# Attention by pairs of heads, with the score matmuls split over two row groups of the array

### What does this kernel compute?

```python
def _attention(q_in, k_in, v_in):
    s = jnp.einsum('bhid,bhjd->bhij', q, k) * SCALE
    p = jax.nn.softmax(s, axis=-1)
    return _merge_heads(jnp.einsum('bhij,bhjd->bhid', p, v))
...
q_in = x @ Wq + _lora(x, ...)                    # x: layer-normed, (8, 224, 512)
out = _attention(q_in, k_in, v_in)               # keys 0..745 of ctx (8, 750, 384)
out_ipa = _attention(q_in, ipa_k, ipa_v)         # keys 746..749
x = x + (out + out_ipa) @ Wo + bo + _lora(...)
...                                              # then a top-2 mixture of 8 experts
```

### What was edited?

The unit of work is now a pair of heads s for one query tile q (u = 2s + q), 16 units a batch. The score matmuls of head 0 use partitions 0 to 63 of Q and K, those of head 1 partitions 64 to 127, and the two alternate, each into banks of its own; Q has no zero halves any more. A unit's scores are computed in one stretch, when both exponentials of the unit before are done. The 4 IPA scores of both heads get one small exponential, with a maximum, a shift and a sum on VectorE. A turn takes four 125-column pieces of one query tile; the values of both heads of a pair are computed together every second unit. The groups are spread anew over the units.

```diff
             def exponentials(...)
-                for i, (a, e) in enumerate(((2, KH), (0, 2))):
-                    last = nc.scalar.activation(prob[:, k % 2, q, :, a:e], ps_s[:, q, :, a:e], ACT.Exp,
-                                                bias=nmax[:, k % 2, q, i:i + 1], accum_out=sums[:, k % 2, q, i:i + 1])
-                last.then_inc(exp_done, 1)
+                nc.scalar.activation(prob[:, u % 2, a, :, 2:KH], ps_s[:, a, :, 2:KH], ACT.Exp,
+                                     bias=nmax[:, u % 2, 0, a:a + 1], accum_out=sums[:, u % 2, 0, a:a + 1]).then_inc(exp_done, 1)
...
+            def ipa_exponentials(b, u):
+                act.wait_ge(ishift_ready, unit_no(b, u) + 1)
+                nc.scalar.activation(iexp[:, u % 2], ishift[:, u % 2], ACT.Exp).then_inc(iexp_done, 1)
...
             # ScalarE, one unit
+                    if more:
+                        ipa_exponentials(*nxt)
+                    if u % 2:
+                        high(b, at[0][:1])
+                    if more:
+                        for a in range(2):
+                            exponentials(*nxt, a)
+                    high(b, at[0][1:] if u % 2 else at[0])
+                    turned_part(b, u, 0)
+                    high(b, at[1])
+                    turned_part(b, u, 1)
...
             # VectorE
+            def maxima(b, u):
+                dve.wait_ge(scores_ready, unit_no(b, u) + 1)
+                nc.vector.tensor_reduce(nmax[:, i, 1], ps_s[:, :, :, 0:2], AX.XY, ALU.max, negate=True).then_inc(imax_ready, 1)
+                nc.vector.tensor_reduce(nmax[:, i, 0, 0:1], ps_s[:, 0, :, 2:KH], AX.XY, ALU.max, negate=True).then_inc(max_ready, 1)
+                dve.wait_ge(imax_ready, unit_no(b, u) + 1)
+                nc.vector.tensor_tensor(ishift[:, i], ps_s[:, :, :, 0:2],
+                                        nmax[:, i, 1].rearrange(...).to_broadcast((TQ, 2, 2, 2)), ALU.add).then_inc(ishift_ready, 1)
+                nc.vector.tensor_reduce(nmax[:, i, 0, 1:2], ps_s[:, 1, :, 2:KH], AX.XY, ALU.max, negate=True).then_inc(max_ready, 1)
+                dve.wait_ge(iexp_done, unit_no(b, u) + 1)
+                nc.vector.tensor_reduce(sums[:, i, 1], iexp[:, i], AX.XY, ALU.add).then_inc(isum_ready, 1)
...
             # TensorE
             def score(...)
-                    pe.wait_ge(exp_done, scores_unit(b, k, q) - 1)
+                    pe.wait_ge(exp_done, 2 * unit_no(b, u))
                 for h in range(2):
-                    for i, (a, m) in enumerate(passes):
-                        mm = nc.tensor.matmul(ps_s[:, q, h, 0:KHP], Q[:, s % 2, a, k % 2, q * TQ:(q + 1) * TQ], K[:, s % 2, m, h, :],
-                                              start=(i == 0), stop=(i == 2))
+                    for i, (x, m) in enumerate(passes):
+                        for a in range(2):
+                            r = slice(a * DH, (a + 1) * DH)
+                            mm = nc.tensor.matmul(ps_s[:, a, h, 0:KHP], Q[r, s % 2, x, q * TQ:(q + 1) * TQ], K[r, s % 2, m, h, :],
+                                                  start=(i == 0), stop=(i == 2))
...
             # TensorE, one unit
+                for u in range(UNITS):
+                    at, more, nxt = slot(b, u, last)
+                    if more:
+                        score(*nxt)
+                    if u % 2 == 0 and u > 0:
+                        values(b, u // 2 - 1)
+                    project(b, at[0])
+                    turn(b, u, 0)
+                    project(b, at[1])
+                    turn(b, u, 1)
+                    project(b, at[2])
+                    turn(b, u, 2)
+                    project(b, at[3])
```

More of the change, by code:

```diff
@@ L46 @@
 PAIRS = HEADS // 2
+UNITS = PAIRS * QT
 XC, CC = D // P, CD // P
@@ L319, in batch_schedule, with take @@
 def batch_schedule():
-    prep = [("ctx", c) for c in range(KCN)] + [("x", q) for q in range(QT)]
-    pair = lambda s: [("k", s, 0), ("k", s, 1), ("q", s)]
+    ctx = [("ctx", c) for c in range(KCN)]
+    xs = [("x", q) for q in range(QT)]
+    keys = lambda s: [("k", s, 0), ("k", s, 1)]
+    query = lambda s: [("q", s)]
     values = lambda g: [("v", g, c) for c in range(KCN)]
[L326 to L337, removed]
+    v0 = values(0)
+    own = ctx + v0[:1] + keys(0) + xs + query(0) + v0[1:] + keys(1)
+    order = []
+    def take(items):
+        order.extend(items)
+        return [(len(order) - len(items) + i, what) for i, what in enumerate(items)]
+    prologue = take(own)
+    slots = []
+    for s in range(PAIRS - 2):
+        v = values(s // 2 + 1)[s % 2 * 3:s % 2 * 3 + 3]
+        slots.append([[], take(query(s + 1)), take(v[:1]), []])
+        slots.append([take(v[1:]), take(keys(s + 2)[:1]), take(keys(s + 2)[1:]), []])
+    last_query = take(query(PAIRS - 1))
+    assert len(order) == GROUPS
+    p = prologue
+    ahead = [[[], p[0:2], p[2:4], []],
+             [p[4:6], p[6:7], p[7:8], p[8:9]],
+             [[], p[9:11], p[11:12], p[12:14]],
+             [p[14:16], p[16:17], p[17:18], p[18:19]]]
+    slots += [[[], last_query, [], []], [[], [], [], []], [[], [], [], []], [[], [], [], []]]
+    ahead = [[[], [], [], []]] * (UNITS - 4) + ahead
+    return prologue, slots, ahead, {what: n for n, what in enumerate(order)}
 def attend(nc, dram, const):
@@ L357, in attend @@
         K = sb("K", [P, 2, 2, 2, KHP], F32R)
-        Q = sb("Q", [P, 2, 2, 2, N], F32R)
+        Q = sb("Q", [P, 2, 2, N], F32R)
         V = sb("V", [KC, 2, KCN, VH, 2 * DH], F32R)
         vipa = sb("vipa_rows", [2, 2, VH * 2 * DH])
[L361 to L365, removed]
+        prob = sb("prob", [TQ, 2, 2, 2, KHP])
+        pT = [sb(f"pT_{p}", [KC, 2 * KCN, N], F32R) for p in "hl"]
+        nmax = sb("nmax", [TQ, 2, 2, 2])
+        ishift = sb("ipa_shifted", [TQ, 2, 2, 2, 2])
+        iexp = sb("ipa_exp", [TQ, 2, 2, 2, 2])
+        sums = sb("sums", [TQ, 2, 2, 2])
+        rsum = sb("rsum", [TQ, 2, 2, 2])
         one = sb("one", [2, 1])
@@ L368, in attend @@
         low_o = sb("low_o", [DH, 2, N])
[L369 to L370 removed]
+        oT = sb("oT", [DH, 2, 2, N])
+        ps_s = psum("ps_s", [TQ, 2, 2, 512])
         ps_t = psum("ps_t", [P, 512])
@@ L388, in attend @@
         scores_ready = sem("scores_ready")
+        imax_ready = sem("imax_ready")
+        ishift_ready = sem("ishift_ready")
+        iexp_done = sem("iexp_done")
+        isum_ready = sem("isum_ready")
         max_ready = sem("max_ready")
@@ L406, in group_no, with unit_no, slot @@
             return b * GROUPS + (n + GROUPS * ahead)
[L408 to L420, removed]
+        def unit_no(b, u):
+            return b * UNITS + u
+        def slot(b, u, last):
+            more = u + 1 < UNITS or not last
+            nxt = (b, u + 1) if u + 1 < UNITS else (b + 1, 0)
+            ahead = [[], [], [], []] if last else aheads[u]
+            return [([(n, w, 0) for n, w in now] + [(n, w, 1) for n, w in then]) for now, then in zip(slots[u], ahead)], more, nxt
+        start_groups = [(n, w, 0) for n, w in prologue]
         def each_batch(engine, first, body):
@@ L451, in store @@
             def store(b, s):
[L453 to L456, removed]
+                sp.wait_ge(out_done, b * PAIRS + (s + 2))
+                dst = dram["oT"][s * P:(s + 1) * P].rearrange("(h d) b n -> d h b n", d=DH)
+                dst = dst[:, :, b, :] if isinstance(b, int) else dst[:, :, bass.ds(b, 1), :].rearrange("d h o n -> d h (o n)")
+                sp.dma_start(dst, oT[:, s % 2]).then_inc(out_stored[s % 2], 16)
             def first():
@@ L465, in first @@
                 sp.wait_ge(cleared, 2)
-                slots = dram["slots"].rearrange("(p s) (h d) -> p (s h) d", p=P, h=2)
-                sp.dma_start(slots, zero[:].rearrange("p (o d) -> p o d", o=1).to_broadcast((P, ROOM * STEP // P * 2, D // 2))).then_inc(zeroed, 16)
+                rows = dram["slots"].rearrange("(p s) (h d) -> p (s h) d", p=P, h=2)
+                sp.dma_start(rows, zero[:].rearrange("p (o d) -> p o d", o=1).to_broadcast((P, ROOM * STEP // P * 2, D // 2))).then_inc(zeroed, 16)
             def body(b, last):
@@ L509, in vipa_rows, with normalise, shared @@
                                         one[:].rearrange("p (o u) -> p o u", o=1).to_broadcast((2, 2, VH * 2 * DH)), ALU.mult).then_inc(vipa_used, 1)
[L511 to L519, removed]
+            def normalise(b, u):
+                i = u % 2
+                pool.wait_ge(rsum_ready, unit_no(b, u) + 1)
+                nc.gpsimd.tensor_tensor(prob[:, i, :, :, 0:2], iexp[:, i],
+                                        rsum[:, i, 1].rearrange("p (a o u) -> p a o u", o=1, u=1).to_broadcast((TQ, 2, 2, 2)), ALU.mult)
+                for a in range(2):
+                    p = prob[:, i, a, :, 2:KH]
+                    last = nc.gpsimd.tensor_scalar(p, p, rsum[:, i, 0, a:a + 1], 1.0, ALU.mult, ALU.mult)
+                last.then_inc(prob_ready, 1)
+            def shared(b, groups):
+                for n, what, ahead in groups:
```

(216 more changed lines are left out.)

25 lines of the change are left out of this document (6 added, 19 removed).

### What does the profiler show before the change?

The page is one execution under the profiler, slowest core; times in us unless marked ns, Lnnn a source line. Parts: engine busy times, 40 slices in busy tenths (PEclk is TensorE's granted clock), DMA queues, the critical chain, the costliest instruction groups (busy, mean ns, idle before and its releaser), DMA issues. The chain is left out here.

```text
span 2028.8 us, 33905 instructions
## 1 busy us (share of the span) xinstructions
PE 1749.2 (86%) x11205; PEld 1600.4 (79%) x11206; DVE 1050.9 (52%) x2294; ACT 878.5 (43%) x2315; POOL 678.9 (33%) x809
## 2 busy tenths in 40 slices
PE   4289999999999999999999999879608899999980
PEld 3189899899899899999999999857507788888770
DVE  2556766766766766766766767565511122111114
ACT  2246656656656656656656656532301122121110
POOL 1123223223223223223223323212166665336506
PEclk9589999999999999999999999989759999999995
DMA  6561001001001001001001000077245332233119
GB/s 195 164 234 40 8 7 40 8 9 38 9 10 39 6 13 36 6 13 36 6 17 32 6 8 8 8 231 216 64 150 204 138 134 80 91 130 134 37 42 290
DMA packets 79927, 149.06 MB, mean 73 GB/s; under 512 B 8368, under 2 KB 45888, under 8 KB 79728
## 3 DMA queue, kind: packets, MB, share of 16 engines
q1 hardware_dynamic: 67168, 103.44, 15.6%
q0 software_dynamic: 10688, 43.00, 6.1%
q10 hardware_dynamic: 1904, 0.56, 0.1%
HBM read 97.17 MB, written 46.14 MB: 71 GB/s over the span
## 5 line engine op out<-in xcount | busy, mean ns | idle before, releaser
L575 ACT ACTIVATE prob<-ps_s,nmax 112x746 f32<-112x746 f32 (+1 forms) x512 | 291.7, 581 | 228.4 <-DVE nmax L657 228.4
L767 PE MATMUL ps_s<-K,Q 128*112 128x376 f32 x1536 | 300.4, 344 | 16.6 <-DVE Q L647 15.9
L515 POOL TENSOR_TENSOR prob<-prob,rsum 112x4 f32<-112x4 f32 x256 | 51.7, 202 | 746.4 <-DVE rsum L662 746.4
L1563 PE MATMUL ps_h<-w,x_slotsT 128*128 128x512 f32 x1152 | 274.8, 397 | 12.4 <-POOL w L1464 10.5
L675 DVE TENSOR_TENSOR pT_l<-ps_t,pT_h 125x448 fp32r<-125x448 f32 x384 | 239.7, 624 | 80.1 <-ACT pT_h L586 69.3
L767 PEld LDWEIGHTS ps_s<-K,Q 128*112 128x112 f32 x1536 | 258.2, 178 | 27.2 <-issue 23.8
L657 DVE TENSOR_REDUCE nmax<-ps_s 112x1 f32<-112x746 f32 (+1 forms) x512 | 251.9, 541 | 26.0 <-PE ps_s L767 24.6
L1563 PEld LDWEIGHTS ps_h<-w,x_slotsT 128*128 128x128 f32 x1152 | 217.5, 191 | 58.0 <-issue 11.2
L780 PE MATMUL ps_t<-ident,prob 112*125 112x112 f32 x1536 | 232.5, 274 | 28.5 <-DVE pT_l L675 16.6
L780 PEld LDWEIGHTS ps_t<-ident,prob 112*125 112x125 f32 x1536 | 210.3, 190 | 38.4 <-DVE pT_l L675 21.8
L516 POOL TENSOR_SCALAR prob<-prob,rsum 112x746 f32<-112x746 f32 x256 | 230.3, 900 | 0.0
(11 more groups left out here) (202 smaller groups left out, 3219.5 us busy)
## 6 DMA issues: line engine op xcount, KB each, us to landing
stage<-in_L_ffn_c_fc POOLq DMA_DIRECT2D x6, 3072.0 KB, 11.4
slots_scratch<-zero SPq DMA_DIRECT2D x1, 15104.0 KB, 48.4
stage<-in_L_ffn_c_proj POOLq DMA_DIRECT2D x6, 1536.0 KB, 7.4
x_slots<-slots_scratch SPq DMA_DIRECT2D x34, 256.0 KB, 2.7
slots_scratch<-y SPq DMA_DIRECT2D x32, 256.0 KB, 2.1
oT_scratch<-oT SPq DMA_DIRECT2D x64, 112.0 KB, 1.7
o_raw<-oT_scratch SPq DMA_DIRECT2D x8, 896.0 KB, 8.7
stage<-in_L_ffn_c_fc SPq DMA_DIRECT2D x2, 3072.0 KB, 11.9
```

What stands on the lines that cost most here:

```text
L575: last = nc.scalar.activation(prob[:, k % 2, q, :, a:e], ps_s[:, q, :, a:e], ACT.Exp, bias=nmax[:, k % 2, q, i:i + 1], accum_out=sums[:, k ...
L767: mm = nc.tensor.matmul(ps_s[:, q, h, 0:KHP], Q[:, s % 2, a, k % 2, q * TQ:(q + 1) * TQ], K[:, s % 2, m, h, :], start=(i == 0), stop=(i == 2))
L1563: mm = nc.tensor.matmul(ps_h[:, j], xT[:, a, c], W1[buf][:, m, c, j * 512:(j + 1) * 512], start=(n == 0), stop=(n == 3 * XC - 1))
```

### What were the times without the change?

| | |
|---|---|
| median of 3 runs | 2031.05 us (2029.64 to 2036.3) |
| span of the profiled execution | 2028.8 us |
| TensorE matmul busy | 1749.2 us (86%) |
| VectorE busy | 1050.9 us (52%) |
| ScalarE busy | 878.5 us (43%) |
| GpSimd busy | 678.9 us (33%) |

### What was predicted before the run?

TensorE was taken to set attention's pace, busy 142.75 of 150 us. Sum: 2031 - 115 (shorter queue) + 50 (waits) = 1966 us, 8 times in 10 between 1915 and 2045 us; slower by over 0.3%: 0.18.

### Faster or slower?

New time over old: 1.0094, so slower.

The changed kernel takes 2051.39 us (median of 4 runs, 2048.32 to 2052.23) against 2031.01 us before (median of 4): ratio 1.0094, 95% interval 1.0074 to 1.0113. It is slower by 20 us, where 1966 us was forecast. The profiled execution has a span of 2049.9 us. Attention, from its first transpose of the context to its last value matmul, takes 1250.5 us against 1230.1; what follows it takes 709 us in both, so the difference lies in attention.

What follows compares the result with a forecast made beforehand.

Steps and rivals of the forecast that it cites:

- The overlap: Attention's score matmuls: two 64-row groups working at the same time shorten TensorE's queue by 0.9 us a unit, 115 us in all.
- the bound of the prediction: Score matmuls of a unit: six paired steps of 0.18 us for twelve, about 1.1 us less, at most 141 us.
- I charge 0.4 us a unit, 50 us: Second turn of a unit: ready at about 6.3 us, TensorE's own work at 5.5 to 5.8; 50 us given back.
- one chain in one kind of unit: From a unit's scores through maxima, IPA steps, exponentials and turned part to the second turn, at about 6.3 us.
- The way to the other side: Row groups do not overlap, scores stay 2.3 us, second-turn wait adds 0.4 to 0.5 us a unit: about 2060 us.

### Why was the prediction wrong?

The forecast was 1966 us: 115 us less on TensorE's queue by the overlap of the row groups, 50 us given back in waits. The kernel took 2051.39 us, 20 us more than before.

**The overlap: the mechanism right, the size somewhat high.** Twelve score matmuls took 1.28 us instead of 2.29, 1.0 us less a unit, where the bound of the prediction was 1.1. The two switches between 128 and 64 rows took back about 0.25 us, so the net gain is about 0.76 us a unit, 97 us, where 0.9 and 115 us were forecast. The Trainium skill says in TensorEngine Tiling (Array Packing), Key Properties, that tiles work independently and that a change of the tiling mode drains the engine. The trace agrees on both, with 1.28 for 2.29 us and with 0.25 us a unit for the two switches, measured against the same order with 128 rows. With the scores put back to 128 rows and all else left new, the kernel took 2164.26 us, 113 us more than the changed one. That this is so near the forecast 115 is in part luck: by the traces 92 us of it are TensorE's own work, 16 us are shorter idle time, which the prediction's term did not hold, and the rest lies before and behind.

**The step that failed: "I charge 0.4 us a unit, 50 us" for the new order.** The new order alone (everything new but the 64-row scores), with 128-row scores, is 133 us slower than the kernel before. This is the main cause of the outcome: 133 us lost by the order, 113 us won by the overlap, 20 us slower. The traces divide the 133 us, from the first transpose of probabilities to the last value matmul:

- TensorE's idle time grew by 81 us, from 57 to 138. Its waits for the turned parts (the high part and the rest of the transposed probabilities, which ScalarE and VectorE write out of PSUM) grew by 84 us, 16.6 to 100.6, and other waits shrank a little.
- The same matmuls, as many of them, occupy TensorE for 44 us more. The prediction put this at nothing. The clock stood at half for 75 us instead of 14, which costs at most half of the difference, 31 us; my estimate from the matmuls at either clock is 21 us. Much of the rest goes with more starts of a new group: at full clock a key matmul holds the queue for 0.190 us instead of 0.179.
- Some 10 us lie before and behind that stretch, 8 of them in a later start. (The profiled spans, 2163.4 and 2028.8 us, differ by 135.)

In the changed kernel itself the idle time grew by 65 us, where the charge was 50, and TensorE's own work shrank by only 49 us, where 115 us were forecast. So the larger miss is in the work, 66 us: the 44 above, and some 23 by which the overlap saved less of it (92) than forecast (115). The smaller is in the waits.

**Why the order costs so much.** Before, the scores of a tile, the values of one head and a projection lay in turn between the three turns of an iteration, as these rows of the trace before show:

```profile
645.06 0.59 PE L780 MATMUL ps_t<-ident,prob 112*125 112x112 f32 x4
645.41 0.36 PE L751 MATMUL ps_g<-wv_h,ctxT_h 128*125 128x256 f32 x1
...
646.56 0.27 PE L791 MATMUL ps_o<-pT_h,V 125*128 125x224 f32 x1
...
647.90 0.59 PE L780 MATMUL ps_t<-ident,prob 112*125 112x112 f32 x4
648.26 0.36 PE L751 MATMUL ps_g<-wv_h,ctxT_h 128*125 128x256 f32 x1
...
650.96 0.59 PE L780 MATMUL ps_t<-ident,prob 112*125 112x112 f32 x4
651.32 2.27 PE L767 MATMUL ps_s<-K,Q 128*112 128x376 f32 x12
653.43 0.59 PE L780 MATMUL ps_t<-ident,prob 112*125 112x112 f32 x4
```

The round trip of a turn over ScalarE and VectorE, 0.53 and 0.61 us and two hand-overs, hid behind mostly 2 to 4 us of matmuls. Now scores and values stand together ahead of the first turn, and the later turns have one projection between them, 1.2 to 1.7 us for the most part. A projection of values, 1.2 us, does not cover the round trip: it leaves a wait of 0.20 us. The first turned part stands behind both exponentials besides. I followed one chain in one kind of unit, to the second turn. There the size was about right: TensorE waits 0.50 us in odd units, and 0.35 us a unit on average over the twelve middle units of a batch. But I let the other turns pass free, and charged no unit at the edges of a batch more than a middle one.

**The edges of the batch were left out.** Of the 85.2 us of waits for turned parts in front of the transposes, 52 lie in the first and the last three units of the batches. The first unit has no values to multiply, and TensorE stood still for 2.4 to 3.4 us behind the exponentials in seven of the eight batches; there the clock was at half for 3.4 or 6.8 us each time. Letting ScalarE and VectorE write the first two turned parts before the exponentials in that unit alone gave 12.8 us (2038.56), with 12.2 us less waiting in the trace. The first turned part ahead of the second value group in odd units gave 20.8 more (2017.77 us, 0.9905 of the kernel before), with 19.0 us less waiting, as the wait there went from 0.50 to 0.23 us. Neither touches TensorE's instructions. So the waits for the turned parts are shown to be a cause, and not merely to go along with it, for 34 us. The other 99 of the 133 us are read from the traces, and no run takes them away; the 30.1 us of waits in the last three units were not tried by themselves.

**The way to the other side had a wrong reason.** It said that the time could end at about 2060 us if the row groups did not overlap. They do overlap, and the time came near that figure for another reason. Without the overlap it is 2164 us, for the same mis-sized charge was in that sum.

The Trainium skill warns in TensorEngine Tiling (Array Packing), PSUM Bottleneck, that tiling speeds up TensorE but not the emptying of PSUM. The trace agrees in part: TensorE does wait longer for the bank to be emptied (85.2 us for 16.6), but VectorE is busy 91 of 150 us and ScalarE 79, so neither is full, and TensorE waits for their order and latency, not for their rate.

### What carries over to other kernels?

A faster block on the bounding engine also takes away the cover under which other engines worked; for each wait behind and around it, ask what lies between the two hand-overs afterwards, at every place of the loop and at its first and last rounds, not only in the middle. Split such a forecast into the new operation and the new order, and price the order as if the operation were the old one: here that run alone stood 133 us above the start. Where one PSUM bank passes between TensorE and two others, and little work covers the hand-overs, try what empties it ahead of long exponentials in their queues: in the first unit of a batch this was worth 12.8 us, after smaller waits that it made elsewhere. For the units between it was not tried.

### What did the hardware show that was not expected?

- Two matmuls on separate 64-row groups, into separate banks, started together, each at the usual length (0.33 us for 376 columns): the starts of one block lie at 0, 0, 0.26, 0.26, 0.43, 0.43 us and so on. Twelve took 1.28 us, where 128-row ones took 2.29.
- The same matmuls, six of one row group and then six of the other, still took only 1.71 us.
- Going from 128 rows to 64 cost about 0.16 us and going back about 0.09 us, when nothing else was waited for.
- Around an idle stretch of 3.42 us (740.46 to 743.88 us), in a stream that was 90% busy and had been idle for 1.40 us shortly before, the granted clock went to 0.5 for 6.8 us, with twelve 64-row scores at 2.22 us for 1.28. At each of the seven waits of this kind it stood at 0.5 for 3.4 or 6.8 us.
